# Two fused layers on one core: layer 2's queries are projected by token tile, half a batch ahead, in split products, and the next batch is prepared inside attention

## The chip, the cores and the metric

The kernel runs on one core of a Trainium2 chip. A core has a matrix engine (PE, with its weight loads PEld), a vector engine (DVE), a scalar engine (ACT), a general engine (POOL) and a queue engine for transfers (SP). Each works through its own list of instructions in order, and semaphores order the lists against each other. The metric is the time of one execution in microseconds (us), as a median over runs; less is better.

## The reference

Two transformer layers over 8 sequences ("batches") of 512 tokens and 128 features. The change touches the attention of layer 2:

```
xn = layernorm(x, g1);  q = xn @ Wq.T;  kv = xn @ Wkv.T;  k, v = kv[..., :64], kv[..., 64:]
q = q.reshape(b, n, 16, 64).transpose(0, 2, 1, 3) * 16        # 16 heads of 64
q, k = l2norm(q) * 4, l2norm(k) * 4                           # one key and value head for all
sim = where(causal, q @ k.T, -max);  out = softmax(sim) @ v
out = layernorm(out.reshape(b, n, 1024) @ Wout.T, g2)
x = x + out + (silu(xn2 @ wg.T) * (xn2 @ wu.T)) @ wd.T        # xn2 = layernorm(x)
```

## The kernel before

The program has three stages. Stage A is layer 1's attention, stage B its top-1 expert layer, and stage C is layer 2 (here from about 590 us on). Stage C does an entry for batch 0 and then `attend(b)` eight times: seven times in a hardware loop (`last=False`) and once behind it (`last=True`). What follows is about stage C.

`attend` exists once for each engine, written out by hand; no scheduler reorders anything. It walks `for n in range(NP)` over eight pairs of heads, called iterations below. PE does in iteration n: `scores(n)` (in three parts, called thirds, in three places of PSUM: rings M, S and W), then a projection of queries (`project_q`), the transposes of a projected pair (`turn_q`), in some iterations a feed-forward product (`gate_up`), `values1(n - 1)`, and in n = 2, 4, 6 also `sums1`. Behind the last iteration comes the tail: softmax sums, `w_down`, eight `spread_sums`, the output projection into `gather`, and among them the next batch's transposes and its first projections.

A projected set of queries passes through all engines before it can be used: PE projects it into the single slot of ring Q, ACT squares it (`squares`), DVE sums the squares (`q_sums`), POOL takes the root (`q_length`, a power), DVE inverts the length (`inverse`) and scales the queries out of the slot into `q_nat` (`q_unit`). Only then is the slot free for the next projection. Later PE transposes them (`turn_q`), ACT moves them twice (`q_turned`, into `q_full` and `q_hi`), and DVE subtracts for the low part (`q_low`), on which `scores` waits.

DVE also copies the values out (`values_out(n - 1)`, behind PE's `values1(n - 1)`), forms the gated product (`silu_up`), and for the next batch does `add_experts`, `row_stats` and `both_norms`. The order in which these stand in DVE's list is the order of the Python code:

```
for n in range(NP):
    if n + 2 < NP:
        q_sums(s, n + 1, b)
    if n + 1 < NP:
        dve.wait_ge(S.free.sem, S.emptied(b, ("q.T", n + 1)))
        q_low(n + 1)
    if n:
        values_out(n - 1)
    if n + 2 < NP:
        q_unit(s, n + 2, b)
    if n < HC:
        silu_up(n)
```

In the profile's names `ring_d` is the slot of ring Q, `pair` and `ring_a` hold scores, `wq_sb` is the query weight, `o_raw` is the transposed input `xa_t`, and `rows`, `k_rows` are the query and key parts that `scores` reads.

Of the kernel before, what the change touches and what calls it, by code (L numbers as in the profile page):

```python
# [16 lines left out]
ALU = mybir.AluOpType  # L17
# [78 lines left out]
PER_R = dict(r_full=7, r_free=7, own=8, var=1, veps=2, rstd=1, xn=1, xa=1, squared=2, sums=3, lens=3, k_n=1, moved=4,  # L96
             picked=1, back=16 * NT, added=1)
PER_C = dict(squared=6, q_full=6, q_free=6, o_full=7, o_free=7, l_full=1, l_free=1, s_full=15, s_free=15, m_full=8, m_free=8, w_full=11, w_free=11,
             e_full=10, e_free=9, own=17, var=1, veps=1, rstd=1,
             sums=6, lens=6, q_lo=8, h1=3, masked=24, pv=4, g_free=2, inverted=1, fin=1, stored=16)  # L100
# [7 lines left out]
N_POOL, N_SETUP, N_SETUP_ALL, N_FIRST, N_LATER = 17, 12, 15, 7, 8  # L108
N_LATE = 8
N_IDENT = 10  # L110
# [141 lines left out]
def two_layers(nc, x, wq, bq, wk, bk, wv, bv, wo, bo, w_router, w1, b1, w2, b2,  # L252
# [4 lines left out]
    with ExitStack() as ctx:  # L257
# [33 lines left out]
        sel = sb("sel", [P, G, 4, HG, 4, D0], F32R)  # L291
# [8 lines left out]
        slots, slots_now = sb("slots", [P, TT], U32), sb("slots_now", [P, NT], U32)  # L300
# [12 lines left out]
        rows = sb("rows", [P, H0, T], F32R)  # L313
# [39 lines left out]
        def parts(c):  # L353
# [9 lines left out]
        q_nat = [t.rearrange("p (g d) -> p g d", d=D1) for t in  # L363
                 (q_nat_sb[:], o_n[:].rearrange("p i e -> p (i e)"))]
        k_nat = k_nat_sb[:].rearrange("p (i r d) -> p i r d", i=NT, r=2)
        q_hi, q_lo = rows[:, 0:QB, :], rows[:, QB:2 * QB, :]
# [41 lines left out]
        s_entry = sem("first_rows_added")  # L408
        s_early, s_clear = sem("out_projection_in"), sem("rows_clear")
        n_first, n_later, n_pool, n_set = [0], [0], [0], [0]  # L410

        def signals(phase, per):
            s = {k: Signal(ctx, nc, phase, k, v) for k, v in per.items()}
            if phase == "B":
                s["in"] = [s["in0"], s["in1"], s["in2"], s["in3"]]
                s["out"] = [s["out0"], s["out1"], s["out2"], s["out3"]]
                return s
            if phase == "R":
# [4 lines left out]
            s["S"] = Ring(s["s_full"], s["s_free"], banks_d[2:3])  # L423
# [19 lines left out]
        SB, SR, SC = signals("B", PER_B), signals("R", PER_R), signals("C", PER_C)  # L443
# [19 lines left out]
        def half_of(s, k):  # L463

            n = (k - 1 if s is SR else k + 1) % 2
            return slice(2 * NT * n, 2 * NT * n + 2 * NT)
# [16 lines left out]
        def _(pe):  # L483
# [247 lines left out]
            def turn_x(b, behind=True):  # L731

                s = SR
                R = s["R"]
                if behind:
                    pe.wait_ge(SC["m_free"].sem, SC["M"].emptied(b - 1, ("probs", NP - 1, 0)))
                    pe.wait_ge(SC["w_free"].sem, SC["W"].emptied(b - 1, ("probs", NP - 1, 2)))
                for name, src, ready in (("xa.T", xa, s["xa"]), ("xn.T", xn, s["xn"])):
                    pe.wait_ge(ready.sem, ready.at(b, 1))
                    pe.wait_ge(R.free.sem, R.fillable(b, name))  # L740
                    turn(R.slot(name), lambda i: src[:, i, :]).then_inc(R.full.sem, R.full.add(1))

            def project_kv(b):
                R = SR["R"]
                pe.wait_ge(R.free.sem, R.emptied(b, "xa.T"))
                pe.wait_ge(R.free.sem, R.fillable(b, "k|v"))
                sl = R.slot("k|v")
                [mm(sl[:, i * P:(i + 1) * P], xa_t[:, i * P:(i + 1) * P], wkv1_sb[:])
                 for i in range(NT)][-1].then_inc(R.full.sem, R.full.add(1))

            def q_of(n, slot):
# [4 lines left out]
            def first_q(b):  # L756

                R = SR["R"]
                for n in range(2):
                    pe.wait_ge(R.free.sem, R.fillable(b, ("q", n)))  # L760
                    q_of(n, R.slot(("q", n))).then_inc(R.full.sem, R.full.add(1))
# [8 lines left out]
            def two_heads(n, i):  # L770

                return q_nat[n % 2][:, 2 * i:2 * i + 2, :].rearrange("p g d -> p (g d)")

            def turn_first_q(b):
                R = SR["R"]
                pe.wait_ge(R.free.sem, R.emptied(b, ("q", 0)))
                pe.wait_ge(R.free.sem, R.fillable(b, "q.T"))
                turn(R.slot("q.T"), lambda i: two_heads(0, i)).then_inc(R.full.sem, R.full.add(1))

            def attend(b, last):  # L780
                s = SC
                Q, O, L, S, M, W, Z = (s[k] for k in "QOLSMWZ")
# [5 lines left out]
                def project_q(n):  # L788
                    pe.wait_ge(Q.free.sem, Q.fillable(b, ("q", n)))
                    q_of(n, Q.slot(("q", n))).then_inc(Q.full.sem, Q.full.add(1))  # L790
# [7 lines left out]
                def turn_q(n):  # L798

                    if n < 2:  # L800
                        pe.wait_ge(SR["r_free"].sem, SR["R"].emptied(b, ("q", n)))
                    else:
                        pe.wait_ge(Q.free.sem, Q.emptied(b, ("q", n)))
# [1337 lines left out]
```

## Time and profile before

| | |
|---|---|
| median of 3 runs | 1251.02 us (1250.19 to 1254.75) |
| the profiled execution | 1254.43 us, its span 1252.5 us |
| busy share of the span | PE 93%, DVE 70%, PEld 63%, ACT 53%, POOL 36% |
| granted PE clock, mean | 0.977 of full speed |
| one batch of the loop | 79.24 us |

The busy share says which engine is the fullest, not what each stretch waits for. The time line has a row for each group of instructions: its start, its length (with the latency of the last one, so groups overlap in these numbers), and in brackets how long the engine idled before it and who ended that. The distance from one start to the next is what a piece of work takes.

### The profile page before, as it was taken

The numbers are of one execution on the slowest core, as the hardware profiler recorded it, in microseconds if no ns is written. First come the engines' busy times: TensorE is split into PE (matmuls) and PEld (weight loads), VectorE is DVE, ScalarE is ACT, GpSimd is POOL, SyncE is SP. The second block draws the span as 40 slices with busy tenths as digits, with TensorE's granted clock in tenths as the row PEclk, the third lists the DMA queues.
The fourth block names the chain that finished last, engine by engine and source line by source line (L and its number), as shares of the span: only waits on it lengthen the run. The fifth ranks groups of instructions, "written<-read, shape, count | busy, mean of one in ns | idle before, by whom it ended". The sixth has DMA issues, their size and how long they took to land.

```text
span 1252.5 us, 26850 instructions
## 1 busy us (share of the span) xinstructions
PE 1163.5 (93%) x8795; PEld 794.3 (63%) x8795; DVE 875.1 (70%) x2425; ACT 668.0 (53%) x1290; POOL 446.4 (36%) x659
## 2 busy tenths in 40 slices
PE   5999999999999998896699998999989999999996
PEld 3656666565656654896566657666676666766765
DVE  7888888888888895564466657666576575765744
ACT  2766676767666655453452644625535355353540
POOL 5222212122222311663362543635426345263330
PEclk8999999999999998898799999999999999999998
DMA  3311112020101000222000000000000000000000
GB/s 88 102 44 44 56 26 56 26 73 18 27 18 26 23 13 1 56 67 52 1 11 1 17 0 8 8 0 15 2 8 8 0 13 4 8 8 0 9 1 9
DMA packets 35012, 29.71 MB, mean 24 GB/s; under 512 B 6528, under 2 KB 27520, under 8 KB 34944
## 3 DMA queue, kind: packets, MB, share of 16 engines
q1 hardware_dynamic: 32640, 24.15, 7.1%
q0 software_dynamic: 2304, 4.72, 1.7%
q8 instruction: 34, 0.56, 0.2%
q14 instruction: 34, 0.28, 0.1%
HBM read 13.72 MB, written 6.75 MB: 16 GB/s over the span
## 4 chain that ended last, share of the span: by engine, by line
PE 33%; issue 10%; DVE 3%; ACT 3%; POOL 1%; ACTq 0%; DVEq 0%; POOLq 0%
PE pair L487 11%; PE ring_a L487 9%; PE gather L487 8%; PE ring_d L487 4%; PE pair L491 2%; ACT arena L1485 2%; POOL q_len L1235 1%; DVE rows L1969 1%; DVE stats L1524 0%; PE ring_a L491 0%; DVE arena L2046 0%; ACT arena L1472 0%; ACT rows L1473 0%; POOL klen L1241 0%; DVE m_cols L2032 0%
## 5 line engine op out<-in xcount | busy, mean ns | idle before, releaser
L1328 ACT ACTIVATE arena<-ring_a 128x384 f32<-128x384 f32 (+1 forms) x512 | 253.6, 550 | 148.4 <-PE ring_a L487 148.2
L1485 ACT ACTIVATE arena<-ring_a 128x1024 f32<-128x1024 f32 x128 | 131.8, 1030 | 160.4 <-PE ring_a L487 160.4
L1089 POOL TENSOR_SCALAR_AFFINE_SELECT arena<-arena 128x512 f32<-128x512 f32 x128 | 82.8, 647 | 367.3 <-ACT arena L1328 367.1
L487 PE MATMUL ring_a<-q_max,rows 128*128 128x384 f32 (+1 forms) x512 | 197.7, 390 | 2.2 <-DVE q_max L1634 1.8
L1620 DVE CUSTOM_DVE_ANT_0 arena<-pair,arena 128x384 bf16<-128x384 f32 (+1 forms) x269 | 161.3, 614 | 23.7 <-PE pair L487 19.1
L1235 POOL TENSOR_TENSOR q_len<-q_sum,exponents 128x8 f32<-128x8 f32 x64 | 105.2, 1644 | 140.6 <-DVE q_sum L1950 140.6
L487 PE MATMUL pair<-arena,v_aug 128*64 128x512 f32 (+3 forms) x1024 | 150.2, 438 | 4.0 <-ACT arena L1485 3.5
L487 PE MATMUL ring_a<-rows,k_rows 64*128 64x384 f32 (+2 forms) x1152 | 125.6, 341 | 14.8 <-DVE rows L1969 13.9
L487 PE MATMUL ring_a<-arena,v_aug 128*32 128x384 f32 (+1 forms) x1024 | 124.1, 556 | 1.6 <-POOL arena L1089 0.6
L487 PEld LDWEIGHTS pair<-arena,v_aug 128*64 128x64 f32 x1024 | 68.4, 136 | 85.4 <-issue 68.0
L1263 POOL TENSOR_SCALAR_AFFINE_SELECT arena<-arena 128x256 f32<-128x256 f32 x256 | 95.6, 404 | 56.2 <-ACT arena L1485 56.2
L487 PEld LDWEIGHTS ring_a<-rows,k_rows 64*128 64x128 f32 x1152 | 93.6, 187 | 33.3 <-issue 15.0
L487 PE MATMUL pair<-rows,q_rows 128*128 128x384 f32 (+1 forms) x269 | 110.0, 411 | 3.4 <-DMA rows<-k_rows 2.6
L487 PEld LDWEIGHTS ring_a<-q_max,rows 128*128 128x128 f32 x512 | 97.0, 191 | 21.1 <-ACT arena L1328 5.3
L1950 DVE TENSOR_REDUCE q_sum<-arena 128x8 f32<-128x512 f32 x64 | 43.7, 683 | 87.1 <-ACT arena L1457 86.8
L2006 DVE COPY arena<-pair 128x512 f32<-128x512 f32 x64 | 44.3, 692 | 81.6 <-PE pair L487 81.6
L1620 DVE CUSTOM_DVE_ANT_0 arena<-gather,arena 128x512 bf16<-128x512 f32 (+1 forms) x124 | 78.2, 630 | 17.4 <-PE gather L487 11.3
L487 PEld LDWEIGHTS pair<-rows,q_rows 128*128 128x128 f32 x269 | 51.3, 191 | 57.4 <-DVE mx L1620 35.2
L1620 DVE CUSTOM_DVE_ANT_0 arena<-ring_d,arena 128x384 bf16<-128x384 f32 (+1 forms) x119 | 73.2, 615 | 9.8 <-PE ring_d L487 6.6
L487 PE MATMUL gather<-wout_sb,arena 128*128 128x128 f32 x512 | 69.1, 282 | 8.9 <-DVE arena L2046 8.9
L487 PE MATMUL gather<-arena,pick_sum 128*32 128x512 f32 (+3 forms) x1024 | 75.5, 436 | 0.0
L487 PEld LDWEIGHTS gather<-wout_sb,arena 128*128 128x128 f32 x512 | 64.9, 195 | 16.2 <-DVE arena L2046 14.5
(266 smaller groups left out, 2151.4 us busy)
## 6 DMA issues: line engine op xcount, KB each, us to landing
rows<-k_rows SPq DMA_DIRECT2D x128, 64.0 KB, 2.0
arena<-in_w SPq DMA_DIRECT2D x16, 256.0 KB, 2.8
slots_y<-arena SPq DMA_DIRECT2D x39, 64.0 KB, 1.8
x_all<-in_x SPq DMA_DIRECT2D x8, 256.0 KB, 4.1
tokens_x<-xn SPq DMA_DIRECT2D x8, 256.0 KB, 3.1
out<-o_t SPq DMA_DIRECT2D x8, 256.0 KB, 2.3
arena<-tokens_x,tokens_now POOLq DMA_INDIRECT x40, 2.7
wq_sb<-in_wq_t SPq DMA_DIRECT2D x1, 512.0 KB, 5.1
```

The lines of the kernel that those rows point to most:

```text
L487: return pe.matmul(out, lhs, rhs, start=start, stop=stop, skip_group_check=True)
L491: return [pe.transpose(slot[:, i * P:(i + 1) * P], tile_of(i), ident[:]) for i in range(n)][-1]
L1089: pool.affine_select(out=v, in_=v, compare_op=ALU.is_ge, fill=0.0, base=0, pattern=[[0, HG], [1 if late else -1, P]], channel_multiplier=- ...
L1235: pool.tensor_tensor(q_len[:, half], q_sum[:, half], exponents[:, 2 * NT:4 * NT], ALU.pow).then_inc(s["lens"].sem, s["lens"].add(1))
L1263: ins = pool.affine_select(out=v, in_=v, compare_op=ALU.is_ge, fill=0.0, base=0, pattern=[[0, 2], [1, P]], channel_multiplier=-1)
L1328: act.activation(probs[:, t % NT, h, 0:many], A.slot(("cols", c))[:, 0:many], ACT.Exp).then_inc(A.free.sem, A.free.add(1))
L1485: act.activation(dst, src, ACT.Exp).then_inc(ring.free.sem, ring.free.add(1))
L1620: dve.tensor_tensor_reduce(dump[:, h % 2, 0:many], M.slot(("max", n))[:, 0:many], masks[:, m, at:at + many], 1.0, LOWEST, ALU.add, ALU.max ...
L1950: dve.reduce_sum(q_sum[:, half_of(s, k)], q_sq, AX.X).then_inc(s["sums"].sem, s["sums"].add(1))
L1969: dve.tensor_tensor(q_lo[:, n % QB, :], q_full, q_hi[:, n % QB, :].bitcast(F32), ALU.subtract).then_inc(s["q_lo"].sem, s["q_lo"].add(1))
L2006: dve.tensor_copy(o1[:, n, :], ring.slot(("o", n))[:]).then_inc(ring.free.sem, ring.free.add(1))
```

## The change

It reorganises how the queries of layer 2 are made.

- A projection is no longer one pair of heads over four token tiles (four fp32 products of 128x128). It is one token tile over eight heads, called a unit u, in three split products (`fp32r`, 128x512): high by high, low by high, high by low. A batch has 8 units: u = 3 to 6 make the first eight heads (group 0), and 7, 0, 1, 2 the other eight (group 1). Each engine's new splits (`move_xa_hi`, `x_split`, `wq_parts`) serve these.
- In `attend(b)` iteration n projects unit n: units 0 to 2 for batch b itself, units 3 to 7 for batch b + 1. So iterations 6 and 7 have a projection as well, and the tail has none. `turn_q` stands in iterations 0, 1, 3, 4, 5, 6 for pairs 2 to 7 (`TURNED`), pairs 0 and 1 are turned in the tail of the batch before.
- The next batch's `xa.T`, `k|v` and key norm move from the tail into iterations 2 to 6; `gate_up` stands at 0 and 4, `silu_up` at 3, 4 and 5; the fetch of the expert rows runs one batch earlier.
- `q_length(n)` now stands behind POOL's masks of iteration n, and on DVE `q_unit(n)` stands last in iteration n.
- The entry makes units 3 to 7 of batch 0, in place of two pairs.

```diff
@@ PE, helper and iteration
-                return [mm(slot[:, i * P:(i + 1) * P], xa_t[:, i * P:(i + 1) * P], wq1_sb[:, n * P:(n + 1) * P])
-                        for i in range(NT)][-1]
+                g, i = group_and_tile(u)
+                return [mm(slot, xa_parts[:, x_part, i * P:(i + 1) * P], wq_parts[:, w_part, g * T:(g + 1) * T],
+                           start=(n == 0), stop=(n == 2)) for n, (x_part, w_part) in enumerate(((0, 0), (1, 0), (0, 1)))][-1]
...
                 for n in range(NP):
                     scores(n)
-                    if n + 2 < NP:
-                        project_q(n + 2)
-                    if n + 1 < NP:
-                        turn_q(n + 1)
-                    if n + 1 < HC:
-                        gate_up(n + 1)
+                    if n < 3 or not last:
+                        project_q(n)
+                    if n in TURNED:
+                        turn_q(TURNED[n])
+                    if n in GATED:
+                        gate_up(GATED[n])
                     if n:
                         values1(n - 1)
                         if n % 2 == 0:
                             sums1(n // 2 - 1)
+                    if not last and n == 2:
+                        turn_xa()
+                    if not last and n == 4:
+                        project_kv()
@@ POOL, iteration
-                    if n + 2 < NP:
-                        q_length(s, n + 1, b)
...
+                    if not last and n == 5:
+                        k_length(b + 1)
+                    if n < 3 or not last:
+                        q_length(s, n, n + 1, b, s["sums"])
+                    if not last and n == 1:
                         both_roots(b + 1)
@@ ACT, iteration, behind the three exps
+                    if not last and n == 2:
+                        act.wait_ge(S.full.sem, S.filled(b, "xa.T"))
+                        move_xa(S.slot("xa.T"))
...
+                        move_xa_hi()
+                    if not last and n == 4:
+                        act.wait_ge(Q.full.sem, Q.filled(b, "k|v"))
+                        move_kv(Q.slot("k|v"), v_next)
@@ DVE, iteration
-                    if n + 2 < NP:
-                        q_sums(s, n + 1, b)
-                    if n + 1 < NP:
-                        dve.wait_ge(S.free.sem, S.emptied(b, ("q.T", n + 1)))
-                        q_low(n + 1)
+                    if not last and n == 3:
+                        x_split(b + 1)
+                    if not last and n == 5:
+                        kv_out(b + 1, Q)
+                    if n < 3 or not last:
+                        q_sums(s, n, n + 1, b, s["sums"])
+                    if n in TURNED:
+                        dve.wait_ge(S.free.sem, S.emptied(b, ("q.T", TURNED[n])))
+                        q_low(TURNED[n])
                     if n:
                         values_out(n - 1)
-                    if n + 2 < NP:
-                        q_unit(s, n + 2, b)
-                    if n < HC:
-                        silu_up(n)
-                    if not last and n == 3:
+                    if n in SILU:
+                        silu_up(SILU[n])
+                    if not last and n == 0:
                         add_experts(b + 1)
-                    if not last and n == 4:
+                    if not last and n == 1:
                         row_stats(SR, lambda i: x_of(b + 1)[:, i, :], b + 1)
-                    if not last and n == 5:
+                    if not last and n == 2:
+                        both_norms(b + 1, 1)
+                    if not last and n == 6:
+                        k_unit(b + 1)
                         both_norms(b + 1, 0)
-                    if not last and n == 6:
-                        both_norms(b + 1, 1)
+                    if n < 3 or not last:
+                        q_unit(s, Q, n, n + 1, b)
```

DVE's list in an iteration with a `silu_up`, from the copy of the values on. The rows of before are those of iteration 1 (`silu_up` is the pair `fulls`, `v_aug`; `q_unit` is `q_len`, `q_rn` and the scaling out of `ring_d`):

```order
L2006 COPY arena<-pair 128x512
L1908 TENSOR_SCALAR q_len<-q_len 128x8
L1909 REGISTER_ALU
L1910 RECIPROCAL q_rn<-q_len 128x8
L1911 REGISTER_ALU
L1960 REGISTER_ALU
L1961 SCALAR_TENSOR_TENSOR o_n<-ring_d,q_rn 128x512
```

There the next five rows are `silu_up`. The changed kernel has in iteration 5 (and alike in 3 and 4):

```order
L2069 COPY arena<-pair 128x512
L2057 REGISTER_ALU
L2059 REGISTER_ALU
L2060 SCALAR_TENSOR_TENSOR fulls<-arena 128x512
L2062 REGISTER_ALU
L2063 SCALAR_TENSOR_TENSOR v_aug<-fulls,arena 128x512
L1975 TENSOR_SCALAR q_len<-q_len 128x8
L1976 REGISTER_ALU
L1977 RECIPROCAL q_rn<-q_len 128x8
L1978 REGISTER_ALU
L2025 SCALAR_TENSOR_TENSOR q_nat<-ring_d,q_rn 128x512
```

The two instructions of `silu_up` moved from behind the scaling that frees the slot of ring Q to ahead of it. In iteration 1 the eight instructions of `row_stats` stand in that place, in iteration 0 those of `add_experts`.

PE's list in the tail, from the last `sums1` row on, before:

```order
L487 MATMUL gather<-arena,pick_sum 32x128 x4
L874 ISA
L876 ISA
L487 MATMUL ring_d<-w_down,v_aug 128x128 x12
L745 REGISTER_ALU
L487 MATMUL ring_a<-wkv_sb,o_raw 128x128 x4
L487 MATMUL ring_a<-wq_sb,o_raw 128x128 x8
L893 REGISTER_ALU
L487 MATMUL pair<-q_max,spread 128x512 x2
```

and of the changed kernel:

```order
L501 MATMUL gather<-arena,pick_sum 32x128 x4
L505 MATMUL ring_a<-ident,q_nat 128x128 x8
L918 ISA
L919 REGISTER_ALU
L501 MATMUL ring_d<-w_down,v_aug 128x128 x12
L934 REGISTER_ALU
L501 MATMUL pair<-q_max,spread 128x512
```

The key, value and query products left the place between `w_down` and the first `spread_sums`; two pairs of transposes came in ahead of `w_down`.

## Rows read from the trace of the kernel before

**Rows 1.** The page, first line.

```profile
span 1252.5 us, 26850 instructions
```

**Rows 2.** Busy time in two windows: stage C's entry, one loop batch.

```profile
599.90:612.03 12.13, 7.39 (x41) 6.24 (x41) 7.86 (x21) 4.41 (x9) 4.25 (x3) 0.78 0.00 0
851.28:930.52 79.24, 74.88 (x673) 52.36 (x673) 50.39 (x109) 37.86 (x60) 34.59 (x51) 1.00 0.02 7
```

**Rows 3.** Time line of PE, that batch (start, length, what, idle before).

```profile
853.42 1.07 PE L487 MATMUL ring_a<-rows,k_rows 64*128 64x384 f32 x12 [0.95 <-DVE rows L1969]
...
866.30 1.07 PE L487 MATMUL ring_a<-rows,k_rows 64*128 64x384 f32 x12
...
874.55 1.07 PE L487 MATMUL ring_a<-rows,k_rows 64*128 64x384 f32 x12
...
880.48 1.09 PE L487 MATMUL ring_a<-rows,k_rows 64*128 64x384 f32 x12
...
882.60 1.16 PE L487 MATMUL ring_d<-wq_sb,o_raw 128*128 128x128 f32 x8
883.60 0.60 PE L491 MATMUL pair<-ident,o_n 128*128 128x128 f32 x4
...
888.72 1.07 PE L487 MATMUL ring_a<-rows,k_rows 64*128 64x384 f32 x12
...
890.83 1.16 PE L487 MATMUL ring_d<-wq_sb,o_raw 128*128 128x128 f32 x8
...
902.61 1.07 PE L487 MATMUL ring_a<-rows,k_rows 64*128 64x384 f32 x12
...
905.29 4.53 PE L487 MATMUL pair<-arena,v_aug 128*64 128x512 f32 x32 [0.50 <-ACT arena L1485]
```

**Rows 4.** Time line of DVE around iteration 4, and its silu_up and row_stats.

```profile
880.60 0.69 DVE L2006 COPY arena<-pair 128x512 f32<-128x512 f32 x1 [0.32 <-PE pair L487]
...
881.83 0.69 DVE L1961 SCALAR_TENSOR_TENSOR o_n<-ring_d,q_rn 128x512 f32<-128x512 f32 x1
...
861.33 0.68 DVE L1997 SCALAR_TENSOR_TENSOR fulls<-arena 128x512 f32<-128x512 f32 x1
862.05 0.69 DVE L2000 SCALAR_TENSOR_TENSOR v_aug<-fulls,arena 128x512 f32<-128x512 f32 x1
...
888.41 0.86 DVE L1524 BATCH_NORM_STATS2 stats<-x_all 128x6 f32 x4
889.42 0.38 DVE L1533 BATCH_NORM_AGGREGATE mv<-stats 128x2 f32<-128x6 f32 x4 [0.15 <-DVE stats L1524]
```

**Rows 5.** Time line of PE in two narrow windows inside one gate_up.

```profile
863.22 0.62 PE L487 MATMUL ring_a<-q_rows,w_gu 128*128 128x512 f32 x2
...
863.45 0.62 PE L487 MATMUL ring_a<-q_rows,w_gu 128*128 128x512 f32 x2
```

**Rows 6.** Time line of ACT at the start of the batch.

```profile
853.08 1.02 ACT L1465 ACTIVATE arena<-ring_a 128x1024 f32<-128x1024 f32 x1
854.61 1.03 ACT L1485 ACTIVATE arena<-ring_a 128x1024 f32<-128x1024 f32 x1 [0.51 <-PE ring_a L487]
...
857.38 0.63 ACT L1472 ACTIVATE arena<-pair 128x512 f32<-128x512 f32 x1
```

**Rows 7.** Time line of PE in the tail of the batch before.

```profile
833.83 2.95 PE L487 MATMUL ring_d<-w_down,v_aug 128*128 128x128 f32 x24
...
837.50 1.95 PE L487 MATMUL ring_a<-wq_sb,o_raw 128*128 128x128 f32 x16
839.21 0.71 PE L487 MATMUL pair<-q_max,spread 128*128 128x512 f32 x2
...
841.16 1.16 PE L487 MATMUL gather<-wout_sb,arena 128*128 128x128 f32 x8 [1.01 <-DVE arena L2046]
```

**Rows 8.** Time line of DVE in the same tail.

```profile
837.82 0.75 DVE L2036 SCALAR_TENSOR_TENSOR q_max<-halves,sumlo_neg,m_cols 128x512 fp32r<-128x512 f32 x1
```

**Rows 9.** Time line of POOL in the entry.

```profile
606.58 1.63 POOL L1235 TENSOR_TENSOR q_len<-q_sum,exponents 128x8 f32<-128x8 f32 x1
```

More of the change, by code:

```diff
@@ L312, in two_layers @@
         q_max = sb("q_max", [P, 2, T], F32R)
-        rows = sb("rows", [P, H0, T], F32R)
+        with nc.sbuf_tensor("sel", [P, G, 4, HG, 4, D0], F32R) as sel, nc.sbuf_tensor("rows", [P, H0, T], F32R) as rows:
+            pass
+        q_parts = sb("q_parts", [P, 2 * QB, T], F32R)
+        wq_parts, xa_parts = sb("wq_parts", [P, 2, H1 * D1], F32R), sb("xa_parts", [P, 2, T], F32R)
+        q_nat = [sb(f"q_nat{g}", [P, NT, 2 * NT, D1]) for g in range(2)]
         v_aug = sb("v_aug", [P, NT, H0, 32])
@@ L729, in _, with turn_xn @@
             credit(pe, SC["pv"])
-            def turn_x(b, behind=True):
+            def turn_xn(b):
                 s = SR
                 R = s["R"]
[L735 to L751, printed above, removed]
-                return [mm(slot[:, i * P:(i + 1) * P], xa_t[:, i * P:(i + 1) * P], wq1_sb[:, n * P:(n + 1) * P])
-                        for i in range(NT)][-1]
[L756 to L761, printed above, removed]
+                pe.wait_ge(s["xn"].sem, s["xn"].at(b, 1))
+                pe.wait_ge(R.free.sem, R.fillable(b, "xn.T"))
+                turn(R.slot("xn.T"), lambda i: xn[:, i, :]).then_inc(R.full.sem, R.full.add(1))
             def turn_k(b):
@@ L798, in turn_q @@
                 def turn_q(n):
[L800 to L803, printed above, removed]
+                    if n == 4:
+                        pe.wait_ge(Q.free.sem, Q.emptied(b, ("u", 2)))
                     pe.wait_ge(S.free.sem, S.fillable(b, ("q.T", n)))
@@ L880, in attend @@
                  for i in range(NT) for c in range(HC)][-1].then_inc(Z.full.sem, Z.full.add(1))
-                if not last:
-                    project_kv(b + 1)
-                    first_q(b + 1)
                 def spread_sums(n):
@@ L1109, in _ @@
             step(pool.memset(v_aug[:], 0.0))
+            step(pool.memset(slots[:, TT:TT + NT], 0))
             step(pool.memset(v_aug[:, :, :, D0:D0 + 1], 1.0))
@@ L1244, in attend @@
                 s = SC
+                M, S, W = s["M"], s["S_last" if last else "S"], s["W"]
                 for name in ("veps", "rstd", "lens", "masked"):
@@ L2085, in _ @@
             both_norms(0, 0)
+            x_split(0)
+            F = SE["F"]
+            dve.sem_inc(F.free.sem, F.free.add(1))
             x_turned(0)
-            kv_out(0)
-            q_sums(SR, 1, 0)
-            k_unit(0)
-            q_sums(SR, 2, 0)
-            q_unit(SR, 0, 0)
-            q_unit(SR, 1, 0)
-            k_turned(0)
-            first_q_turned(0)
+            kv_out(0, F)
+            for u in range(3, UNITS):
+                q_sums(SE, u, u - 2, 0, SC["sums"] if u == UNITS - 1 else SE["usums"])
+                if u == 3:
+                    k_unit(0)
+                if u > 3:
+                    q_unit(SE, F, u - 1, u - 3, 0)
+                if u == 6:
+                    k_turned(0)
+            q_unit(SE, F, UNITS - 1, UNITS - 3, 0)
+            for n in range(2):
+                first_q_turned(0, n)
             with dve.Fori(0, B - 1) as b:
```

329 lines of the change are left out of this document (186 added, 143 removed).

## The prediction

> **What bounds the kernel now.** I read the busy times by window first, then PE's time line, then the time lines of the engines that PE waits for. A loop batch takes 79.24 us and PE is busy in 74.88 of them [rows 2], so PE is the limit and a batch holds about 4.4 us in which it waits. Seven such batches, the entry and one last batch make stage C. PE's line shows where the waits are: 0.95 at the first scores, for DVE's low part of the queries, and 0.50 ahead of the values in iteration 7, for ACT's exponentials, where no projection fills the time [rows 3]; in the tail 1.01 for DVE's scaling [rows 7].
>
> The reader should see something else as well, which no wait shows. In iteration 4 PE starts its scores at 880.48, which is also the moment when the values of the iteration before are done, and its projection at 882.60, 2.12 later. Where nothing holds it, the same stretch lasts 2.11 (888.72 to 890.83) [rows 3]. DVE starts copying those values at 880.60 and its scaling, which frees the slot of ring Q, ends at 881.83 + 0.69 = 882.52 [rows 4]. So the slot is free 0.08 before PE wants it: in the iterations without `sums1` this chain (copy, `inverse`, scaling) has no slack at all. Whatever is put into DVE's list between the copy and the scaling comes out of PE's time.
>
> **The change part by part.** All sums below are per loop batch, from start to start on PE. With iteration 4's projection 1.00 long (882.60 to 883.60), what follows a projection is 5.12 to the next scores with `sums1` (883.60 to 888.72), and 5.93 - 2.11 - 1.00 = 2.82 without it (874.55 to 880.48 for the whole iteration) [rows 3].
>
> *The products.* Three split products take the place of four fp32 ones. Their shape is that of `gate_up`, whose second and third start 0.23 apart [rows 5]. Three are 0.69; the fp32 transposes behind want a little for the switch, so I take 0.80 and keep 0.69 and 1.00 (no cheaper than before) as bounds. Sixteen instructions in the tail cost 839.21 - 837.50 = 1.71 [rows 7], so the projections cost 6 x 1.00 + 1.71 = 7.71 and now 8 x 0.80 = 6.4.
>
> The Trainium skill, "TensorE: Matmul & The Clock Gate", section "Back-to-back issue gap", gives about 131 ns for each 512-column product in a sustained stream of weight loads and products. By it a unit is 0.39, and the 64 units of the eight batches would cost 64 x 0.41 = 26 us less than in my sum. The trace does not agree: it has 0.23 for this very shape.
>
> *Start of the batch to scores(2)*, before 866.30 - 851.28 = 15.02 [rows 2, 3]. Pairs 0 and 1 are ready, so the 0.95 and its like go, and one of the three `gate_up` leaves (1.1 to 1.2, by 853.42 - 851.28 less the 0.95). But ACT moves the first `gate_up` until 853.08 + 1.02, 2.8 into the batch, and only then does the first exponential. From it to the first move of a turned pair are 857.38 - 854.61 = 2.77; two moves of 0.63 follow [rows 6]; then DVE does `q_low` (0.69), `add_experts` (two instructions of the same size, about 1.45) and `q_unit` (1.3: the next instruction starts about 0.6 after a copy's start, and 882.52 - 880.60 - 0.6 is 1.3) [rows 4]. That is 2.8 + 2.8 + 1.2 + 0.7 + 1.4 + 1.3 = 10.2, and unit 1 is projected at 10.3, where PE could have been at about 9. Then 0.80 + 2.82: 13.9. Gain 1.1, all of it the moved `gate_up`.
>
> *Iteration 2.* Ahead of unit 1's scaling now stands `row_stats`, 889.42 + 0.38 - 888.41 = 1.39 [rows 4]. Unit 2 is projected at 2.12 + 1.39 = 3.5 in place of 2.11. With 0.80 + 5.12 (the transposes are now those of `xa`): 9.4, against 874.55 - 866.30 = 8.25. Cost 1.2.
>
> *Iteration 3.* `x_split` waits for two ACT moves behind these transposes and ends at about 2.2, so it costs 0.1; ACT's exponentials start 0.3 later and the low part for scores(4) comes 0.2 late. 2.11 + 0.1 + 0.80 + 2.82 + 0.2 = 6.0 against 5.93.
>
> *Iteration 4.* `silu_up(0)` stands ahead of unit 3's scaling: 862.05 + 0.69 - 861.33 = 1.41 [rows 4]. Projection at 3.5, then 0.80 + 5.12 + 1.1 for `gate_up`. Then `project_kv` wants the slot of unit 4. DVE is through copy, `silu_up(1)` and `q_unit` 2.04 + 1.41 = 3.5 after the values, PE is there after `sums1`, 2.3 after them: 1.3 of wait, and the product itself 0.86 (half of the 1.71). 12.7 against 8.24. Cost 4.4.
>
> *Iteration 5:* 2.11 + 0.80 + 2.82 = 5.7, gain 0.2. *Iteration 6:* `silu_up(2)` as before, 3.5 + 0.80 + 5.12 = 9.4 against 902.61 - 888.72 - 5.93 = 7.96. Cost 1.5. *Iteration 7* to the end of the sums: a projection (0.80, and some 0.2 of wait behind `k_unit` and `both_norms`) takes the place of the 0.50 and its switch. Cost 0.4.
>
> *Tail.* Before, 851.28 - 833.83 = 17.45 from the end of the sums. The products for keys, values and queries (2.6) are gone, but they were the cover of DVE's chain, which ends at 837.82 + 0.75, 4.74 in [rows 8]. PE now has 0.9 of transposes and 2.8 of `w_down` (837.50 - 833.83 less 0.86) and waits 1.1 for it. What is late next is DVE's first scaling; freed of the two sums of the next batch it comes about 1.2 earlier, so the output products start at 6.1 in place of 841.16 - 833.83 = 7.33 [rows 7]. Their stretch loses 0.9 of transposes and the small waits, and gains 0.3 where `q_low` stands between two scalings. 14.8. Gain 2.65.
>
> Sum: -1.1 + 1.2 + 0.1 + 4.4 - 0.2 + 1.5 + 0.4 - 2.65 = +3.65 for a batch, seven times: **+25.6**.
>
> *Entry*, before 12.13 from the first transposes to the first `gate_up` [rows 2]. Five units go through the same slots where two pairs did. A power on POOL is 1.63 [rows 9], a sum and a scaling on DVE 0.69 + 1.3 = 2.0, so a further unit costs 2.0. Three more are 6.0, `x_split` 0.7, the second turned pair with its moves 0.9: **+7.6**, behind nothing, as PE has nothing else there.
>
> *Last batch.* No `add_experts`, `row_stats` or next units: 1.9 less at the start, 0.75 in iteration 2, 0.5 each in 3 and 5, and 1.05 more in 4 for `gate_up`: **-2.6**.
>
> Hidden and costed at nothing: the split of the weights (an ACT copy and one DVE instruction while the core waits for the expert rows at about 590 us), the earlier fetch (POOL is idle in the tail, four issues of about 1.1), one small memset. Without cover they would be some 3 us, once.
>
> In all 25.6 + 7.6 - 2.6 = +30.6. The profiled execution took 1254.43 us for its span of 1252.5 [rows 1], so 1285.0; the median stood 3.4 below that execution: **1282 us**.
>
> **The rivals.**
> 1. *My forecast*: the slot of ring Q is freed too late in iterations 1, 2, 4 and 6 and at `project_kv`. 1271 to 1293 with the product's bounds (64 units x 0.11 less or x 0.20 more). Chance 0.70.
> 2. *The change does what it says* (the other side): the scaling is ready when PE comes, the waits are gone and nothing takes their place. Then a batch loses the 1.3 + 1.4 + 1.4 + 1.3 + 1.4 + 0.2 = 7.0 of new waits, 75.9 us, and the sum is -3.35 x 7 + 7.6 - 2.6 = -18: 1233. It decides if DVE's chain from the values to the free slot stays at or under 2.1. For it speaks only that DVE is idle a third of the batch; against it that the idle time lies before the copy, not behind it. Even at half the waits (3.5 a batch) the result is about even at 1257. Chance 0.10 for 1245 and less.
> 3. *Only the three waits behind `row_stats` and `silu_up` appear* (4.2 a batch), and those at the start and at `project_kv` are hidden by ACT and `sums1` moving with them: 2.6 x 7 less, 1264. Chance 0.12.
> 4. *The three products overlap further* than `gate_up`'s do, and a unit takes 0.4 in place of 0.80: 64 x 0.4 = 26 less, 1256. Against it stand the 0.23 of [rows 5], for it nothing here. Chance 0.04. It is the case that the rule of the Trainium skill named above would give. *More waits than I see*, as on the single S slot, over 1293: 0.04.
>
> **How the numbers follow.** The time is that of the first case. The range 1260 to 1293 takes in case 3 and the bounds of the product, and leaves out about 0.18. A measurement of this kernel tells about 0.5% from no change, 6 us. Faster 0.10 (case 2), same 0.05 (the product's rival or half the waits), slower 0.85.
>
> **What would show it.** PE should wait about 1.4 ahead of the projections in iterations 2, 4 and 6, each ended by DVE's scaling into `q_nat`, and 1.3 ahead of `wkv_sb` products; a unit should start its successors 0.8 after itself; the wait ahead of the first scores should be gone; PE should wait about 1.1 ahead of the first `spread` product; the stretch from the entry's first transposes to the first `gate_up` should be near 20; a batch near 82.9. The forecast is wrong if the scaling's row ends before PE's scores do in those iterations, or if the three products take much less than 0.69.

## The result

The changed kernel takes **1274.87 us** (median of 4 runs, 1269.71 to 1278.52), beside 1250.61 for the kernel before on the same chip (4 runs): a ratio of 1.0177, 95% interval 1.015 to 1.0204. It is 1.8% slower, 7 us under the forecast and inside its range. The profiled execution took 1278.52 for a span 24.0 longer than that of [rows 1].

The page of the changed kernel, first lines:

```profile
span 1276.5 us, 26056 instructions
## 1 busy us (share of the span) xinstructions
PE 1161.0 (91%) x8475; PEld 774.5 (61%) x8475; DVE 876.3 (69%) x2426; ACT 683.2 (54%) x1314; POOL 451.0 (35%) x665
```

Its busy time in the entry and in the third loop batch (window, length, then busy time and count of PE, weight loads, DVE, ACT, POOL, then granted clock, DMA share, GB/s), which answers to [rows 2]:

```profile
599.90:619.85 19.95, 10.24 (x44) 7.99 (x44) 13.30 (x34) 8.35 (x16) 11.59 (x10) 0.67 0.02 4
866.30:947.91 81.61, 74.38 (x636) 49.67 (x634) 50.43 (x108) 39.66 (x62) 34.49 (x51) 1.00 0.02 6
```

A batch is 2.37 longer although PE is busy 0.50 less: idle time rose from 4.36 to 7.23. PE's time line of that batch, beside [rows 3, 7], shows where:

```profile
869.17 0.96 PE L501 MATMUL ring_a<-q_parts,k_rows 64*128 64x512 f32 x6 [0.27 <-ACT arena L1523]
...
876.30 0.96 PE L501 MATMUL ring_d<-wq_parts,xa_parts 128*128 128x512 f32 x3 [0.97 <-DVE q_nat L2025]
877.10 0.60 PE L505 MATMUL pair<-ident,q_nat 128*128 128x128 f32 x4
...
879.93 1.07 PE L501 MATMUL ring_a<-q_parts,k_rows 64*128 64x384 f32 x12
...
883.18 0.97 PE L501 MATMUL ring_d<-wq_parts,xa_parts 128*128 128x512 f32 x3 [1.07 <-DVE q_nat L2025]
884.08 2.37 PE L501 MATMUL pair<-arena,v_aug 128*64 128x512 f32 x16
...
898.52 0.96 PE L501 MATMUL ring_d<-wq_parts,xa_parts 128*128 128x512 f32 x3 [0.97 <-DVE q_nat L2025]
...
906.32 1.16 PE L501 MATMUL ring_d<-wkv_sb,o_raw 128*128 128x128 f32 x8 [0.87 <-DVE q_nat L2025]
...
916.39 0.96 PE L501 MATMUL ring_d<-wq_parts,xa_parts 128*128 128x512 f32 x3 [1.01 <-DVE q_nat L2025]
...
937.93 0.70 PE L501 MATMUL pair<-q_max,spread 128*128 128x512 f32 x2 [1.07 <-issue]
939.19 1.16 PE L501 MATMUL gather<-wout_sb,arena 128*128 128x128 f32 x8 [0.56 <-DVE arena L2114]
```

Five waits stand ahead of a projection (four of a unit, one of the keys and values), all ended by DVE's scaling into `q_nat`: 0.97 in iteration 1, 1.07 in 2, 0.97 and 0.87 in 4, 1.01 in 6, 4.89 in all. The waits of 0.95 and 0.50 in [rows 3] are gone. Two small ones are new and were not foreseen: 0.27 and 0.28 ahead of the third part of scores 0 and 1, where ACT still moves the `gate_up` products. In the tail 1.07 and 0.56 stand in place of the 1.01 of [rows 7]; DVE's chain behind the 1.07 ends at 937.83, PE's product starts at 937.93.

DVE's time line behind iteration 3's values shows why the waits are there, and why they are shorter than forecast:

```profile
895.40 0.69 DVE L2069 COPY arena<-pair 128x512 f32<-128x512 f32 x1
896.01 0.68 DVE L2060 SCALAR_TENSOR_TENSOR fulls<-arena 128x512 f32<-128x512 f32 x1
896.73 0.69 DVE L2063 SCALAR_TENSOR_TENSOR v_aug<-fulls,arena 128x512 f32<-128x512 f32 x1
897.34 0.17 DVE L1975 TENSOR_SCALAR q_len<-q_len 128x8 f32<-128x8 f32 x1
897.53 0.20 DVE L1977 RECIPROCAL q_rn<-q_len 128x8 f32<-128x8 f32 x1
897.77 0.69 DVE L2025 SCALAR_TENSOR_TENSOR q_nat<-ring_d,q_rn 128x512 f32<-128x512 f32 x1
```

The scores of iteration 4 start at 895.36 and the projection at 898.52. The chain in between is one copy, the two instructions of `silu_up` (1.33 from start to start) and `inverse`, which takes 0.43 from `q_len` to the scaling. In [rows 4] 1.23 pass from the copy's start to the scaling's; here 2.37 - 1.33 = 1.04, so 0.2 of overhead is gone, and the copy starts 0.04 behind the values, not 0.12. The chain is 3.16 to 3.25 in iterations 2, 4 and 6, where I had 3.5. DVE does not idle between the copy and the scaling, so the lengths from POOL are there in time: it is DVE's own list that is late.

### The profile page after: what moved, and what is told of

Its sections match the earlier page's. It is cut to its first block, busy times and chain, and to the rows that moved or that the text cites. A ratio compares the mean times of both kernels' runs of the same rounds, so it can differ in the third digit from the quotient of the medians.

```text
span 1276.5 us, 26056 instructions
## 1 busy us (share of the span) xinstructions
PE 1161.0 (91%) x8475; PEld 774.5 (61%) x8475; DVE 876.3 (69%) x2426; ACT 683.2 (54%) x1314; POOL 451.0 (35%) x665
## 4 chain that ended last, share of the span: by engine, by line
PE 35%; DVE 10%; issue 4%; ACT 3%; POOL 1%; DVEq 0%; ACTq 0%; POOLq 0%
PE pair L501 13%; PE gather L501 9%; PE ring_a L501 5%; PE ring_d L501 5%; DVE m_cols L2101 2%; DVE q_nat L2025 2%; PE pair L505 2%; ACT arena L1543 2%; DVE fulls L2060 1%; PE ring_a L505 1%; DVE q_rn L1977 1%; DVE stats L1589 1%; DVE q_len L1975 0%; DVE arena L2114 0%; DVE fulls L2109 0%
## 5 line engine op out<-in xcount | busy, mean ns | idle before, releaser
L1296 POOL TENSOR_SCALAR_AFFINE_SELECT arena<-arena 128x256 f32<-128x256 f32 x256 | 99.3, 413 | 183.9 <-ACT arena L1543 183.1
L501 PE MATMUL ring_a<-q_parts,k_rows 64*128 64x384 f32 (+2 forms) x1152 | 126.5, 342 | 4.1 <-ACT arena L1523 4.0
L1269 POOL TENSOR_TENSOR q_len<-q_sum,exponents 128x8 f32<-128x8 f32 x64 | 109.4, 1709 | 48.3 <-DVE q_sum L2018 48.3
L501 PEld LDWEIGHTS ring_a<-q_parts,k_rows 64*128 64x128 f32 x1152 | 92.7, 187 | 24.9 <-issue 10.9
L501 PE MATMUL ring_d<-wq_parts,xa_parts 128*128 128x512 f32 x180 | 57.5, 427 | 29.4 <-DVE q_nat L2025 28.6
L501 PEld LDWEIGHTS gather<-wout_sb,arena 128*128 128x128 f32 x512 | 68.0, 198 | 8.7 <-DVE arena L2114 7.1
```

The costliest lines, as they stand in the source:

```text
L501: return pe.matmul(out, lhs, rhs, start=start, stop=stop, skip_group_check=True)
L1269: pool.tensor_tensor(q_len[:, half_of(u)], q_sum[:, half_of(u)], exponents[:, 2 * NT:4 * NT], ALU.pow).then_inc(s["lens"].sem, s["lens"].a ...
L1296: ins = pool.affine_select(out=v, in_=v, compare_op=ALU.is_ge, fill=0.0, base=0, pattern=[[0, 2], [1, P]], channel_multiplier=-1)
```

## The experiments

**1. The scaling first.** DVE's `q_unit` goes directly behind `values_out` in every iteration but 2, so that nothing stands between the copy and the freed slot; the work is the same.

```diff
                         values_out(n - 1)
+                    if n != 2 and (n < 3 or not last):
+                        q_unit(s, Q, n, n + 1, b)
...
-                    if n < 3 or not last:
+                    if n == 2:
                         q_unit(s, Q, n, n + 1, b)
```

> The changed kernel with DVE's q_unit(n) right behind values_out(n - 1) (ahead of add_experts, row_stats, silu_up, k_unit) in all iterations but 2. Theory (the slot of ring Q is freed late because of DVE's order): PE's waits of 1.07, 0.97 and 1.01 us ahead of the projections of iterations 2, 4 and 6 and of 0.87 ahead of the key and value product go to about 0.1 each, the 0.97 of iteration 1 to about 0.25; that is about 4.5 us a batch, 7 batches: 1275 - 31 = about 1243 us. Rival (the square, sum, power chain itself is late, whatever DVE's order): the waits stay at 0.7 or more with POOL's power as the one who ends them, and the time stays within 1268 to 1278.

Measured 1250.01 (10 runs), ratio to the kernel before 0.9985 (0.9963 to 1.0007). A batch lost 3.96 of its 81.61. Busy time of its second loop batch, and what is left of the waits in it (PE's time line):

```profile
774.26:851.91 77.65, 74.41 (x635) 49.68 (x634) 51.39 (x108) 39.37 (x62) 36.45 (x51) 1.00 0.03 7
```

```profile
777.12 0.97 PE L501 MATMUL ring_a<-q_parts,k_rows 64*128 64x512 f32 x6 [0.28 <-ACT arena L1523]
...
783.54 0.96 PE L501 MATMUL ring_d<-wq_parts,xa_parts 128*128 128x512 f32 x3 [0.26 <-DVE q_nat L2025]
...
789.28 0.96 PE L501 MATMUL ring_d<-wq_parts,xa_parts 128*128 128x512 f32 x3
```

PE is as busy as before the edit, and its idle time fell from 7.23 to 3.24: all of the gain was waiting, and it was DVE's order that made it. The 1243 was too hopeful. What the expectation takes off the waits adds up to 4.24, not 4.5; 0.48 is left in iteration 6, where 0.1 was expected (the 0.26 of iteration 1 was foreseen); and seven times 3.96 is 27.7, where the medians differ by 24.9, for which the clock, below, is the likely reason. Both waits that are left are POOL's: ahead of these two scalings DVE itself waits for the power, 0.77 and 0.71. Its time line ahead of the one of iteration 6:

```profile
896.89 0.17 DVE L1975 TENSOR_SCALAR q_len<-q_len 128x8 f32<-128x8 f32 x1 [0.71 <-POOL q_len L1269]
```

So the rival of this experiment, a late power, is what limits next, once DVE's order is right.

**2. Only in iterations 3 to 5.** `q_unit` goes ahead of `silu_up` alone, and stays behind `add_experts` and `row_stats`.

```diff
                         values_out(n - 1)
+                    if n in SILU and not last:
+                        q_unit(s, Q, n, n + 1, b)
...
-                    if n < 3 or not last:
+                    if (n < 3 or not last) and n not in SILU:
```

> The changed kernel with q_unit ahead of silu_up in iterations 3, 4 and 5 only; row_stats and add_experts stay ahead of it. Theory: only the waits of iteration 4 (0.97), 6 (1.01) and ahead of the key and value product (0.87) go, 2.85 us a batch, 20 us in all: about 1255 us, while iterations 1 and 2 keep 0.97 and 1.07. Rival (power chain late): no change, 1268 to 1278. A rival in which only one shared cause delays everything would move all five waits.

Measured 1264.92, ratio 1.012 (1.0072 to 1.0167); a batch is 79.50, 2.1 less. In PE's time line the waits of 0.97 and 1.07 in iterations 1 and 2 stand as they were, both waits of iteration 4 are gone and 0.48 is left in iteration 6. Each wait answers to the instructions in front of its own scaling. The target of 1255 took the whole 2.85 away, of which 0.48 stayed; 7 x 2.1 gives 1260, which two of the four runs show (1260.66 and 1260.77, mean granted clock 0.98), while the other two took 1269 at 0.97.

**3. The power first.** The rival reading is that the lengths come late from POOL, not the scaling from DVE. POOL's powers go ahead of the masks.

```diff
                 for n in range(NP):
+                    if not last and n == 5:
+                        k_length(b + 1)
+                    if n < 3 or not last:
+                        q_length(s, n, n + 1, b, s["sums"])
                     p = probs1[:, n % PB]
```

> The changed kernel with POOL's q_length(n) (and k_length) ahead of the masks of iteration n, as in the kernel before; DVE's order stays. Theory (DVE's order): the scaling waits for DVE's own list, so the time stays within 1270 to 1279, or gets longer if the values now wait for masks that stand behind the power. Rival (the power is late because it stands behind the masks): about 1.0 us less ahead of each projection, 1250 or less.

Measured 1321.32, ratio 1.0541 (1.0497 to 1.0586). Every wait ended by the scaling stayed (1.26, 1.07, 1.25, 0.92 and 1.53 in that batch, none of them shorter), and now the masks come late for the values. PE's time line:

```profile
896.42 1.24 PE L501 MATMUL ring_d<-wq_parts,xa_parts 128*128 128x512 f32 x3 [1.26 <-DVE q_nat L2025]
...
953.01 2.38 PE L501 MATMUL pair<-arena,v_aug 128*64 128x512 f32 x16 [2.49 <-POOL arena L1300]
```

As the cause of these five waits that rival is out. The size of the loss was a miss: POOL in order waits for the sum of a unit before it masks, and I had not priced that.

**4. The same order in the kernel before.** If order is the cause, the kernel before must suffer from it as well.

```diff
-                    if n + 2 < NP:
-                        q_unit(s, n + 2, b)
                     if n < HC:
                         silu_up(n)
+                    if n + 2 < NP:
+                        q_unit(s, n + 2, b)
```

> The kernel before the change with one edit: silu_up(n) ahead of q_unit(n + 2) on DVE, in iterations 0, 1 and 2. Theory: what stands ahead of q_unit comes out of PE's time where no sums1 follows: about +0.5 us in iteration 1 (part of it fits into DVE's wait for the power) and +1.1 in iteration 2, nothing in 3, so about 1.6 us in each of 8 batches, 13 us: about 1264 us. Rival (the new waits come from the new products or the changed POOL order, not from DVE's order): 1249 to 1253 us, no change.

Measured 1267.25, ratio 1.0117 (1.0077 to 1.0156), with the work, products and look-ahead of the kernel before. PE's time line of it has the new waits ahead of projections:

```profile
868.50 1.16 PE L487 MATMUL ring_d<-wq_sb,o_raw 128*128 128x128 f32 x8 [0.50 <-DVE q_nat_sb L1961]
...
873.27 1.08 PE L487 MATMUL ring_a<-rows,k_rows 64*128 64x384 f32 x12
...
876.77 1.16 PE L487 MATMUL ring_d<-wq_sb,o_raw 128*128 128x128 f32 x8 [1.33 <-DVE o_n L1961]
```

The 1.33 agrees with the 1.41 of `silu_up` [rows 4] less the slack of 0.08, on which the forecast was built, and the projection stands 3.50 behind the scores, the forecast's 3.5. A batch is 81.06, 1.83 longer, which is the sum of the two waits.

**5. The sums first.** PE does the last `sums1` ahead of the turned `xn` and keys, and DVE starts the tail with its reciprocal; the moves of turned tiles go between the later scalings.

```diff
                 values1(NP - 1)
+                sums1(NP // 2 - 1)
...
-                sums1(NP // 2 - 1)
...
-                if not last:
-                    x_turned(b + 1)
-                    k_turned(b + 1)
...
-                    if n in (1, 3) and not last:
-                        first_q_turned(b + 1, n // 2)
+                    if n == 1 and not last:
+                        x_turned(b + 1)
+                    if n == 2 and not last:
+                        k_turned(b + 1)
+                    if n in (4, 6) and not last:
+                        first_q_turned(b + 1, n // 2 - 2)
```

> The changed kernel with the tail in another order: PE does the last sums1 ahead of the transposes of the normalised x and the key, DVE does its reciprocal chain ahead of x_turned and k_turned, which go between the scalings of the output products. Theory (the tail's products were the cover of DVE's reciprocal): 0.95 us of transposes now lie beside the reciprocal, PE's wait of 1.07 ahead of the first spread product falls to about 0.1, the 0.56 behind it stays; 0.95 x 7 = 6.6 us less, and about 3 more if the drops of PE's clock to 0.50 behind this pair of waits (two of seven batches in the profile, 1.62 us each) go with the wait: 1265 to 1268 us. Rival (the output products are late for another reason, DVE's own load): no change or slower, 1273 to 1278, with the wait moved to the scalings.

Measured 1265.47, ratio 1.0104 (1.0072 to 1.0137). PE's time line in the tail:

```profile
929.40 0.70 PE L501 MATMUL pair<-q_max,spread 128*128 128x512 f32 x2 [0.20 <-issue]
930.70 1.16 PE L501 MATMUL gather<-wout_sb,arena 128*128 128x128 f32 x8 [0.59 <-DVE arena L2110]
```

The 1.07 is 0.20; a batch is 80.7, 0.9 less, seven times 6.3. The rest of the 9.4 is likely the clock, below; it is no more than runs of one kernel differ.

**6. One fp32 product per unit** in place of three split ones; the splits are still made.

```diff
-                return [mm(slot, xa_parts[:, x_part, i * P:(i + 1) * P], wq_parts[:, w_part, g * T:(g + 1) * T],
-                           start=(n == 0), stop=(n == 2)) for n, (x_part, w_part) in enumerate(((0, 0), (1, 0), (0, 1)))][-1]
+                return mm(slot, xa_t[:, i * P:(i + 1) * P], wq1_sb[:, g * T:(g + 1) * T])
```

> The changed kernel with each unit projected by one fp32 product of 128x512 in place of three split ones; the splits themselves are still made. By the rows of before, 8 instructions of 128 columns at 0.107 are 0.86 us for the same arithmetic, a unit of split products takes 0.80 to 0.90. Theory (the product's form is worth little, its cost is near that of fp32): within 3 us of the changed kernel, 1272 to 1279. Rival (split products are the gain of the change and hide a larger loss): 0.2 or more for each of 64 units, 1288 us or more.

Measured 1288.67, ratio 1.028 (1.0244 to 1.0315): the split earns its place. My number missed, and the rival's 1288 came out. PE's time line:

```profile
884.09 1.13 PE L501 MATMUL ring_d<-wq_sb,o_raw 128*128 128x512 f32 x2 [0.96 <-DVE q_nat L2024]
885.05 0.60 PE L505 MATMUL pair<-ident,q_nat 128*128 128x128 f32 x4
```

What follows a unit starts 0.96 after it, not 0.80. A batch is 82.73, 1.12 longer, so the waits do not take the difference up. They stand as they were (0.96, 1.07, 1.06, 0.87, 1.02): a longer product makes PE later, but with it the values, and so the copy at the head of DVE's chain. Seven batches give 7.8. In the profiled execution the rest of its 13.9 is 1.0 that lies ahead of stage C, and a clock that falls in three loop tails in place of one and for longer behind the last batch.

**7. The first `gate_up` early.** In the entry PE waits for two moves of turned tiles, not four, ahead of `gate_up(0)`.

```diff
-                pe.wait_ge(SR["moved"].sem, SR["moved"].at(b, 4))
+                pe.wait_ge(SR["moved"].sem, SR["moved"].at(b, 2))
```

> The changed kernel, where the first gate_up of a batch waits for the first two moves of ACT (normalised x and key) in place of all four. In the loop these are done long before. In the entry PE can do this product (2.0 us at the low clock) while the turned queries are still moved and split. Theory (the entry is a chain through DVE, POOL and ACT in which PE has nothing to do): the entry gets 1.5 to 2 us shorter, the batches stay: 1273 us, not more than the timing can just tell. Rival (the entry is longer because of PE's clock or the products): no change in the stretch from the first transposes to the first scores.

Measured 1271.92, ratio 1.0154 (1.0123 to 1.0185). The entry is 17.67 (598.93 to 616.60) in place of 19.95; 0.26 comes back as a wait behind it. The effect of about 2 is seen in the entry's rows; in the times it lies within what runs of one kernel differ.

**8. Edits 1, 5 and 7 together.**

> The three edits together: q_unit right behind values_out, the last sums1 ahead of the transposes, the early gate_up. Theory (three separate places): 1250 of the first of them, less 6.6 and up to 3 for the tail, less 1.5 to 2 for the entry: 1239 to 1242 us, 0.8% under the kernel before. Rival (they share slack, since the reordered tail loads DVE where the next batch begins): 1245 to 1250.

Measured 1236.0 (6 runs), ratio 0.987 (0.9847 to 0.9893): faster than both kernels, and 3 under the range expected. One wait of size is left in a batch, 0.47 in iteration 6. POOL's time line there has the keys' power in front of the queries':

```profile
890.98 1.01 POOL L1274 TENSOR_TENSOR klen<-ksum,exponents 128x4 f32<-128x4 f32 x1
891.96 2.17 POOL L1268 TENSOR_TENSOR q_len<-q_sum,exponents 128x8 f32<-128x8 f32 x1
```

**9. The queries' power first in iteration 5**, in addition to 8.

```diff
-                    if not last and n == 5:
-                        k_length(b + 1)
                     if n < 3 or not last:
                         q_length(s, n, n + 1, b, s["sums"])
+                    if not last and n == 5:
+                        k_length(b + 1)
```

> The combination of the three edits (scaling first, sums first, first gate early) with one more edit: on GpSimd the power of the keys' lengths stands behind that of the queries' lengths in iteration 5, not ahead of it. Theory: the last wait of a batch that is ended by the scaling of a unit, 0.47 in iteration 6, comes from that order (the keys' power takes 1.0 and runs while the queries' power is due), so it goes: a batch 76.3 in place of 76.75, seven times, 1233 in all. Rival: the keys' scaling on VectorE is late next, and the wait moves to iteration 7 or to the turned keys in it: 1236, a batch still at 76.7.

Measured **1233.48** (6 runs), ratio 0.9846 (0.9819 to 0.9872). Busy time of its third loop batch, then the group of unit products in the changed kernel and, under it, in this one (count, busy, mean ns, idle time before and what ended it):

```profile
842.65:918.87 76.22, 74.29 (x636) 49.66 (x634) 51.11 (x108) 39.12 (x62) 35.47 (x51) 1.00 0.02 7
```

```profile
L501 PE MATMUL ring_d<-wq_parts,xa_parts 128*128 128x512 f32 x180 | 57.5, 427 | 29.4 <-DVE q_nat L2025 28.6
```

```profile
L501 PE MATMUL ring_d<-wq_parts,xa_parts 128*128 128x512 f32 x180 | 57.7, 429 | 3.0 <-DVE q_nat L2024 2.1
```

The theory's numbers, 76.3 a batch and 1233, came out. PE's work is that of the changed kernel to 0.1 us a batch; 28.6 of waiting for the scaling are 2.1.

**10. A longer wait in the tail.** The rounding copy of 0.43 ahead of the `spread` products is done three times over in the changed kernel.

```diff
                 dve.tensor_copy(hi, rsum).then_inc(s["own"].sem, s["own"].add(1))
                 dve.wait_ge(s["own"].sem, s["own"].at(b, s["own"].n))
+                dve.tensor_copy(hi, rsum).then_inc(s["own"].sem, s["own"].add(1))
+                dve.wait_ge(s["own"].sem, s["own"].at(b, s["own"].n))
+                dve.tensor_copy(hi, rsum).then_inc(s["own"].sem, s["own"].add(1))
+                dve.wait_ge(s["own"].sem, s["own"].at(b, s["own"].n))
```

> The changed kernel with a longer wait in the tail: the rounding copy of 0.43 that precedes the spread products is done three times over, so VectorE's chain and TensorE's wait ahead of the first spread product grow by about 0.92 in each of the eight batches (from 1.07 to 2.0). The results don't change. Theory (the granted clock falls to half behind the tail's two waits, and the longer TensorE stands still there the surer): the drop, seen behind that wait in one batch of seven with 1.07, comes in nearly every one, and costs 1.6 each: 8 x 0.92 + 6 x 1.6 = 17, 1292. Rival (the drops fall where they will and have nothing to do with this wait): 8 x 0.92 = 7.4, 1282, and still one or two drops in the batches.

Measured 1283.51, ratio 1.0244 (1.0208 to 1.0279). PE's time line in the first loop batch's tail, where the output products are stretched, and in the second's, where they are not:

```profile
688.28 0.70 PE L501 MATMUL pair<-q_max,spread 128*128 128x512 f32 x2 [1.99 <-issue]
689.53 1.34 PE L501 MATMUL gather<-wout_sb,arena 128*128 128x128 f32 x8 [0.55 <-DVE arena L2118]
...
772.39 0.71 PE L501 MATMUL pair<-q_max,spread 128*128 128x512 f32 x2 [2.00 <-issue]
773.65 1.16 PE L501 MATMUL gather<-wout_sb,arena 128*128 128x128 f32 x8 [0.55 <-DVE arena L2118]
```

A batch is 82.53, 0.93 longer, and 3 of 7 have a drop of the clock. The rival's number, 1282, came out and not the 1292: with the wait doubled the drop is not in nearly every batch. A weaker effect of the length is not ruled out by 3 of 7.

## Why the prediction was right

**The mechanism** was the forecast's first case: the chain behind the values had no slack, and what the change puts into it comes out of PE's time. Shown by taking it out (1, 2, 8, 9), by putting it into the kernel before (4), and by ruling POOL out as the cause of these waits (3, and the DVE rows under the result).

**The terms**, in us. The stretches of a loop batch run from one first-scores product to the next:

| stretch | forecast | measured |
|---|---|---|
| start to scores 2 | 13.9 | 13.63 |
| iteration 2 | 9.4 | 9.33 |
| iteration 3 | 6.0 | 6.10 |
| iteration 4 | 12.7 | 12.05 |
| iteration 5 | 5.7 | 5.80 |
| iteration 6 | 9.4 | 9.10 |
| iteration 7 to the sums' end | 10.9 | 10.78 |
| tail | 14.8 | 14.82 |
| batch, more than before | 3.65 | 2.37 |
| entry, more than before | 7.6 | 7.8 |
| last batch | -2.6 | -2.15 |

**What was mis-sized** is the one term of the waits: 1.3 and 1.4 each in iterations 1, 2, 4, 6 and at `project_kv` measured 0.87 to 1.07. I took the chain as that of [rows 4] plus the inserted instructions (3.5), and 3.2 came out: the copy starts sooner, `silu_up` takes 1.33 from start to start and not 1.41, and from the copy to the scaling 0.2 is gone. That 0.2 does not hang on what stands ahead of `inverse`. In experiment 1 `inverse` stands directly behind the copy, as it did before, and the scaling starts 1.04 behind the copy's start, not 1.23; in experiment 4, the kernel before, `silu_up` stands between, and `q_len` to the scaling still takes 0.65, not 0.43 (DVE's time lines of 1, then of 4, DVE's iteration 1 in both):

```profile
864.95 0.69 DVE L2069 COPY arena<-pair 128x512 f32<-128x512 f32 x1 [0.43 <-PE pair L501]
...
865.99 0.69 DVE L2025 SCALAR_TENSOR_TENSOR q_nat<-ring_d,q_rn 128x512 f32<-128x512 f32 x1
```

```profile
875.37 0.29 DVE L1908 TENSOR_SCALAR q_len<-q_len 128x8 f32<-128x8 f32 x1
...
876.02 0.69 DVE L1961 SCALAR_TENSOR_TENSOR o_n<-ring_d,q_rn 128x512 f32<-128x512 f32 x1
```

So it goes with the kernel: the changed one is quicker through these three instructions. The wait at `project_kv` was also added up wrongly, as 3.5 - 2.3 is 1.2 and not 1.3. The five waits are 6.8 in the forecast and 4.89 measured, 1.9 less; the 0.55 of `gate_up`'s moves that I missed and small differences leave 1.28 a batch, 7 x 1.28 = 9.0. Against it stand 0.2 in the entry, 0.45 in the last batch and one clock drop of 1.62. 30.6 - 9.0 + 2.3 = 23.9, and the spans differ by 24.0.

**The product** was sized right: 0.80 to the transposes (876.30 to 877.10), 0.90 to the values (883.18 to 884.08). The Trainium skill, "TensorE: Matmul & The Clock Gate", section "Back-to-back issue gap", has 131 ns for a 512-column product in a sustained stream and about 216 for an isolated one. Three products in 0.80 and a switch agree with the second and not with the first, so the case in which the units overlap further did not come.

**The rivals.** The range given with the first case, 1271 to 1293, does not follow from its bounds: 64 units at 0.11 less or 0.20 more are 7 less or 13 more than 1282, 1275 to 1295. The whole range of 1260 to 1293 holds the result either way. "The change does what it says" was put at 1233 by taking the 7.0 of waits out. Its condition, a chain of at most 2.1, was not met by the change. Experiment 9 takes 1233.48, but that the two numbers agree is luck: the waits measured 4.89 and not 7.0, moving DVE's scalings alone gave 1250 (experiment 1), and 1233 was reached only with the tail and the entry reordered too, which that rival did not have. What the order withheld was there; it was not where the rival had put it. The third rival (waits only behind `row_stats` and `silu_up`) fell with the 0.97 of iteration 1 and the 0.87 at `project_kv`.

**Open:** why `inverse` and the step to the scaling are 0.2 quicker in the changed kernel. From `q_len` to `q_rn` about 0.1 is gone, from `q_rn` to the scaling another 0.1; the changed kernel has one register instruction less there, as the lists in "The change" show, but no run takes it out by itself.

## What to carry to other kernels

Before an instruction list is filled up with prepared work, look for places where an engine frees a buffer at the same moment as another wants it: no wait shows there, and the slack is the difference of two rows (here 0.08). Put the instruction that frees the buffer first and the work ahead of it behind, on every engine of the chain; here four edits of order alone turned 1.8% slower into 1.5% faster with the same work. Then look again, on the next engine: with DVE in order it was POOL's power that was late. And check what a removed piece of work covered: here the projections of the tail had hidden a wait of 1.07.

## What the runs showed that I had not expected

**The clock.** The granted clock in one tail of the changed kernel (windows of 1 us, columns as above), where the same two waits stand as in the others:

```profile
1100.00:1101.00 1.00, 0.06 (x1) 0.00 (x0) 0.96 (x3) 0.00 (x0) 0.00 (x0) 1.00 0.00 0
1101.00:1102.00 1.00, 0.71 (x2) 0.37 (x2) 0.99 (x3) 0.00 (x0) 0.00 (x0) 1.00 0.00 0
1102.00:1103.00 1.00, 0.61 (x3) 0.61 (x4) 1.00 (x3) 0.00 (x0) 0.00 (x0) 0.75 0.00 0
1103.00:1104.00 1.00, 1.00 (x7) 1.00 (x7) 0.53 (x1) 0.43 (x1) 0.00 (x0) 0.50 0.00 0
1104.00:1105.00 1.00, 1.00 (x5) 0.90 (x5) 0.15 (x1) 0.65 (x2) 0.00 (x0) 0.50 0.00 0
1105.00:1106.00 1.00, 1.00 (x7) 1.00 (x6) 0.54 (x1) 0.00 (x0) 0.00 (x0) 0.54 0.00 0
1106.00:1107.00 1.00, 1.00 (x10) 0.95 (x9) 0.43 (x1) 0.00 (x0) 0.00 (x0) 1.00 0.00 0
```

PE had been idle for most of 1100 to 1101 and part of the two microseconds behind; then the clock stands at 0.50, 1.2 of 2.4 GHz, for some 3 us in which PE is busy throughout, and that batch is 83.22 long, not 81.60: 1.62 lost. I counted such drops by the granted clock in every tail. Where 1.07 or 2.0 stands ahead of the first `spread` product and 0.55 behind it (the changed kernel, experiments 1, 2, 3, 6, 7 and 10), 19 of 49 loop batches have one. In those with 0.20 and 0.59 (5, 8 and 9) there is none in 21, and in the kernel before and experiment 4, with 1.01 and, some 4 us later, 0.22, none in 14. So in the loop the drop goes with this pair of waits, and a wait of 1.01 by itself does not bring it. The doubled wait of experiment 10 has it in 3 of 7, 1.07 in 16 of 42. The tail behind the last batch is another matter. PE waits longer there in all kernels, as in the kernel before:

```profile
1233.90 0.71 PE L487 MATMUL pair<-q_max,spread 128*128 128x512 f32 x2 [1.90 <-issue]
```

There the clock falls in 8 of the 12 profiled executions, among them the kernel before and experiments 5, 8 and 9. Whether a longer wait makes the drop surer therefore stays open, and so does what picks the batch.

The expectation of experiment 5 has "two of seven batches" for the changed kernel; it is one. The other long batch is the first, 83.27, which starts at a clock of 0.50 out of the entry, as that of the kernel before does (80.77).

Drops are the likely reason why experiment 1 came out above what the waits alone give, and why 5 gained more. Among the ten runs of experiment 1 the fastest (1246.56) has a mean granted clock of 0.98 and the slowest (1254.93) one of 0.968; no experiment holds the clock fixed.

**The start of stage C** moves from execution to execution: its first transposes stand at 594.28 in experiment 10 and at 602.56 in experiment 3, with the same code ahead of them. A single span tells nothing below some 8 us; the batch lengths do, which in one execution agree to 0.05 but for the first batch and those with a drop.
